# Eight-core attention and feed forward: the third part of the rows projected among attention, the last part tile by tile, one block with shared buffers

### What does this kernel compute?

```python
x = x + attn(layernorm(x))      # 4 x 4096 x 2048, 16 heads of 128, 4 key/value groups, causal
                                #   att = 50*tanh(q.k/sqrt(128)/50); softmax; y @ Wo.T + bo
x = x + ffn(layernorm(x))
def ffn(x):                     # router of 8 experts, top 2, rank 8 corrections
    w    = top2(sigmoid(x @ W_router))                        # normalised
    gate = x @ W_gate + x@sA@sB/8 + sum_e w_e * x@A_e@B_e/8   # W_gate, W_up: 2048 x 5504
    up   = x @ W_up   + ... same form
    h    = silu(gate) * up
    return h @ W_down + ... same form                         # W_down: 5504 x 2048
```

### What was edited?

Blocks M and E become one. The rows are now four parts of four tiles. Parts 0 and 1 each keep their own pass of gate, up and down. Part 2 is projected, normalised and routed among the attention slots, and parts 2 and 3 share the third pass after attention. Part 3's first three y tiles are transposed among the last 14 slots, and its projection, normalisation and transposes follow tile by tile, with the first gate step of part 2 in between; there ScalarE does the normalisation. The weights of `o` are now read once for each of the parts 2 and 3. The x loads of a part come before its y loads, the bias is loaded into the four `xr` buffers and added by VectorE, and the ring has 6 slots throughout. The hidden values of the last pass lie in the buffers of keys, values and queries.

```diff
-def stage_order(st, NF):
-    o = [("E", "load", st, 0, 0), ("W", 6)]
-    for k in range(st.ntl):
+def part_order(pt):
+    o = [("E", "loadx", pt, 0, 0)] + [("E", "loady", pt, k, 0) for k in range(2)] + [("W", 6)]
+    for k in range(4):
         for h in range(2):
-            o += [("P", "ytr", st, k, h), ("E", "ytr", st, k, h)]
+            o += [("P", "ytr", pt, k, h), ("E", "ytr", pt, k, h)]
+        if k < 2:
+            o.append(("E", "loady", pt, k + 2, 0))
+    o += [("E", "bias", pt, k, 0) for k in range(4)]
...
+def last_part_orders(pt, ps):
+
+    early = [("E", "loady", pt, k, 0) for k in range(2)]
+    for k in range(3):
+        for h in range(2):
+            early += [("P", "ytr", pt, k, h), ("E", "ytr", pt, k, h)]
+        if k == 0:
+            early.append(("E", "loady", pt, 2, 0))
...
+    late = [("E", "loady", pt, 3, 0)] + proj(0, range(4), range(3))
+    for h in range(2):
+        late += [("P", "ytr", pt, 3, h), ("E", "ytr", pt, 3, h)]
+    late += proj(0, range(4), [3]) + proj(1, range(4), range(4)) + proj(2, range(4), range(4))
+    fill = [x for x in gate_order(ps, 0, 0)]
+    for k in range(4):
+        late += proj(3, range(4), [k]) + [("E", "ln", pt, k, 0)]
+        if k >= 2:
+            late += norm_tr(k - 2)
+    late += fill[0:4] + norm_tr(2) + fill[4:] + norm_tr(3)
+    return early, late + route_order(pt) + gate_order(ps, 0, 1)
...
+                if kind == "loadx":
+                    if p.n < 3:
+                        for i in range(4):
+                            if r0:
+                                s.wait_ge(ost[i], 4 * q0)
+                            s.dma_start(B.xr[i][:], bo[None, i * 512:(i + 1) * 512].broadcast_to([128, 512])) \
+                                .then_inc(ldbo, 16)
+                    if r0:
+                        s.wait_ge(fap, r0)
+                        s.wait_ge(ftr, 2 * r0)
+                        for k in range(4):
+                            s.wait_ge(xst[k], 16 * p.n)
+                        if p.n < 3:
+                            s.wait_ge(dmm, q0)
...
+                    for k in range(4):
+                        s.dma_start(p.x1(k), xp[2 * (r0 + k) * 128:(2 * (r0 + k) + 1) * 128, 0:C]) \
+                            .then_inc(ldx1, 16)
...
-                    if w == first[st] + nr:
-                        p.wait_ge(ldx1, 16 * (st.r0 + st.ntl))
-                        for k in range(st.ntl):
-                            p.dma_start(st.x1(k), bo[None, :].broadcast_to([128, C]),
-                                        accum_op=ALU.add).then_inc(ldbo, 16)
...
+                def h_last(f, a, b):
+                    src, f0 = ((kf, 0), (vt, 16), (qe, 32))[min(f // 16, 2)]
+                    o = (f - f0) * 1024
+                    return src[:, o + a:o + b]
...
+                order = part_order(parts[0]) + pass_order(passes[0], NF) + part_order(parts[1]) \
+                    + pass_order(passes[1], NF) + part_order(parts[2])
+                order.insert(order.index(("P", "rt", parts[2], 0, 0)), ("E", "loadx", parts[3], 0, 0))
+                toks = [("A", n) for n in range(A0)] + weave(order, A0, NS - 14)
+                toks += [("A", n) for n in range(NS - 14, NA)]
+                early, late = last_part_orders(parts[3], passes[2])
+                at = toks.index(("A", NS - 14))
+                toks = toks[:at] + early + toks[at:] + late
+                for k in range(4):
+                    toks.insert(toks.index(("A", NS - 12 + 3 * k)) + 1, ("E", "bias", parts[3], k, 0))
+                for m in range(1, NF):
+                    toks += gate_order(passes[2], m, 0) + gate_order(passes[2], m, 1)
+                toks += down_order(passes[2], NF)
...
-        sE = ExitStack()
-        with sE:
-            B = Bufs(sE, "e", 8, 1024)
...
```

More of the change, by code:

```diff
@@ L59, in ring_order, with __init__ @@
[L59 to L65, removed]
-    return w
-def stage_order(st, NF):
-    o = [("E", "load", st, 0, 0), ("W", 6)]
-    for k in range(st.ntl):
+class Part:
+    def __init__(self, n, x1, rows, yT, ydst, lnT, ldst, rhs):
+        self.n = n
+        self.r0 = 4 * n
+        self.x1 = x1
+        self.row = rows
+        self.yT = yT
+        self.ydst = ydst
+        self.lnT = lnT
+        self.ldst = ldst
+        self.rhs = rhs
+        self.col = 512 if n == 3 else 0
@@ new lines, with __init__, part_ring, pass_ring @@
+class Pass:
+    def __init__(self, n, parts, h, down_banks):
+        self.n = n
+        self.parts = parts
+        self.ne = len(parts)
+        self.ntl = 4 * self.ne
+        self.r0 = parts[0].r0
+        self.e0 = parts[0].n
+        self.h = h
+        self.db = down_banks
+def part_ring(pt):
+    return [("o", pt, cb, s) for cb in range(4) for s in range(4)], [("agu", pt, i, 0) for i in range(2)]
+def pass_ring(ps, NF, first=0):
+    w = []
+    for m in range(first, NF):
+        w += [("g", ps, m, 0), ("u", ps, m, 0)]
+    w += [("ad", ps, i, 0) for i in range(2)]
+    w += [("d", ps, cb, s) for cb in range(4) for s in range((NF + 4) // 4)]
+    return w
@@ L80, in stage_order @@
                 if s == 3:
[L81 to L85, removed]
+                    o.append(("E", "o", pt, cb, k))
+    o += [("W", 4), ("E", "sq", pt, 0, 0), ("E", "ln", pt, 0, 0), ("W", 2)]
+    for k in range(4):
+        if k < 3:
+            o.append(("E", "ln", pt, k + 1, 0))
         for h in range(2):
-            o += [("P", "ltr", st, k, h), ("E", "ltr", st, k, h)]
+            o += [("P", "ltr", pt, k, h), ("E", "ltr", pt, k, h)]
@@ L88, in stage_order, with route_order @@
         o.append(("W", 1))
-    for k in range(st.ntl):
-        o.append(("P", "rt", st, k, 0))
-    o.append(("E", "rt", st, 0, 0))
+    return o + route_order(pt)
+def route_order(pt):
+    o = [("P", "rt", pt, k, 0) for k in range(4)] + [("E", "rt", pt, 0, 0)]
     for x in range(2):
[L93 to L98, removed]
@@ L99, in stage_order @@
-    for x in range(2):
[L100 to L111, removed]
+        o += [("P", "xa", pt, x, c) for c in range(4)]
@@ L112, in stage_order, with gate_order, down_order @@
+    o += [("P", "wt", pt, k, 0) for k in range(4)] + [("E", "wt", pt, 0, 0)]
+    return o + [("E", "xa", pt, x, 0) for x in range(2)]
+def gate_order(ps, m, e):
+    o = []
+    for x in range(2):
+        o += [("P", "gu", ps, (m, e, x), c) for c in range(4)]
+    return o + [("E", "gu", ps, m, e)]
+def down_order(ps, NF):
+    o = []
+    for e in range(ps.ne):
+        o += [("P", "rad", ps, e, c) for c in range(8)] + [("E", "rad", ps, e, 0)]
     for cb in range(4):
         for s in range((NF + 4) // 4):
-            for k in range(st.ntl):
-                o.append(("P", "d", st, (cb, s), k))
+            for k in range(ps.ntl):
+                o.append(("P", "d", ps, (cb, s), k))
@@ L116, in stage_order, with pass_order, proj, norm_tr @@
                 if s == (NF + 4) // 4 - 1:
-                    o.append(("E", "d", st, cb, k))
+                    o.append(("E", "d", ps, cb, k))
     return o
+def pass_order(ps, NF):
+    o = []
+    for m in range(NF):
+        o += gate_order(ps, m, 0)
+    return o + down_order(ps, NF)
+def last_part_orders(pt, ps):
[5 more added lines that the diff above has]
+            early.append(("E", "loady", pt, 2, 0))
+    def proj(cb, ss, ks):
+        o = []
+        for s in ss:
+            for k in ks:
+                o.append(("P", "o", pt, (cb, s), k))
+                if s == 3:
+                    o.append(("E", "o", pt, cb, k))
+        return o
+    def norm_tr(k):
+        o = []
+        for h in range(2):
+            o += [("P", "ltr", pt, k, h), ("E", "ltr", pt, k, h)]
+        return o
+    late = [("E", "loady", pt, 3, 0)] + proj(0, range(4), range(3))
+    for h in range(2):
+        late += [("P", "ytr", pt, 3, h), ("E", "ytr", pt, 3, h)]
[7 more added lines that the diff above has]
+    return early, late + route_order(pt) + gate_order(ps, 0, 1)
@@ L567, in ring_source, with gu_banks, ltr_bank, ytr_bank @@
                 return wd[a, b], 2048
-            def sp_ffn(s, st, kind, a, b, B):
-                r0 = st.r0
+            def gu_banks(ps, m, e):
+                if ps.ne == 1:
+                    return (FB[2], FB[3]) if m % 2 == 0 else (FB[0], FB[1])
+                if m == 0 and e == 0:
+                    return FB[0], FB[1]
+                o = (2, 3) if m == 0 else ((FB[2 * e], FB[2 * e + 1]) if m % 2 else (2 * e, 2 * e + 1))
+                return o
+            def ltr_bank(pt, i):
+                return i % 4 if pt.n == 3 else FB[i % 4]
+            def ytr_bank(pt, i):
+                return i % 2 if pt.n == 3 and i >= 6 else FB[i % 4]
+            def sp_ffn(s, p, kind, a, b, B):
+                r0 = p.r0
                 q0 = 4 * r0
                 def x1_chunk(i):
-                    cb, k = divmod(i, st.ntl)
+                    cb, k = divmod(i, p.ntl)
                     q = q0 + i
@@ L580, in x1_chunk @@
```

(158 more changed lines are left out.)

359 lines of the change are left out of this document (139 added, 220 removed).

### Where does the old version spend its time?

How to read it: one execution, slowest core, us unless ns; L and a number is a source line. 1 busy time by engine, 2 the same in 40 slices (tenths; PEclk the granted TensorE clock), 3 DMA queues, 4 the chain that set the end, 5 groups by cost and what they waited for, 6 DMA issues and landing times. The chain is left out here.

```text
span 3808.7 us, 58663 instructions; the slowest of 8 cores (3761.7 to 3808.7 us)
## 1 busy us (share of the span) xinstructions
PE 3357.8 (88%) x18983; PEld 1636.0 (43%) x19348; DVE 1005.6 (26%) x2090; ACT 1592.5 (42%) x3386; POOL 297.7 (8%) x576
## 2 busy tenths in 40 slices
PE   1999996698999998977999999946799999999887
PEld 0444443344444444444444444423344444444333
DVE  0777884233222111113111110101431111110000
ACT  0755444766666665656666666620000000000000
POOL 0100000010000000000000000001000000000000
PEclk8999997598999999989999999977889999999998
DMA  9423213284666667784666667768524343434663
GB/s 171 140 71 88 75 47 77 91 149 110 113 115 114 105 111 137 134 196 102 113 105 114 105 109 124 138 148 184 153 48 83 71 82 72 81 68 74 116 116 85
DMA packets 118143, 412.73 MB, mean 108 GB/s; under 512 B 13664, under 2 KB 26592, under 8 KB 106848
## 3 DMA queue, kind: packets, MB, share of 16 engines
q0 software_dynamic: 67968, 271.78, 43.3%
q1 hardware_dynamic: 49888, 137.17, 11.8%
HBM read 613.54 MB, written 50.33 MB: 174 GB/s over the span
## 5 line engine op out<-in xcount | busy, mean ns | idle before, releaser
L982 ACT ACTIVATE tsb<-pb 128x512 f32<-128x512 f32 x1088 | 649.5, 597 | 626.9 <-PE pb L1064 545.3
L992 ACT ACTIVATE esb<-tsb 128x512 bf16<-128x512 f32 x1088 | 676.6, 622 | 14.3 <-DVE tsb L1013 14.3
L1080 PE MATMUL pb<-vt,esb 128*128 128x129 bf16 x4352 | 436.0, 228 | 84.5 <-ACT esb L992 50.9
L1080 PEld LDWEIGHTS pb<-vt,esb 128*128 128x128 bf16 x4352 | 298.9, 100 | 433.3 <-issue 360.2
L1064 PE MATMUL pb<-qb,kf 128*128 128x512 bf16 x1031 | 410.2, 401 | 18.7 <-DVE vsb L1043 9.3
L456 PE MATMUL pb<-wqb,lnT 128*128 128x512 bf16 x1000 | 229.7, 379 | 1.3
L1013 DVE TENSOR_TENSOR tsb<-tsb,cmsk 128x512 f32<-128x512 f32 x128 | 88.0, 689 | 403.1 <-ACT tsb L982 383.4
L456 PE MATMUL pb<-wkb,lnT 128*128 128x512 bf16 x502 | 118.8, 388 | 67.2 <-ACT lnT L325 66.6
L1064 PEld LDWEIGHTS pb<-qb,kf 128*128 128x128 bf16 x1088 | 111.1, 102 | 134.2 <-issue 24.8
L332 ACT ACTIVATE junk<-pb 128x128 bf16<-128x128 f32 x384 | 100.8, 277 | 160.0 <-PE pb L456 159.5
L648 ACT ACTIVATE tg0e<-pb 128x512 f32<-128x512 f32 x43 | 25.7, 597 | 304.1 <-PE pb L855 304.1
(11 more groups left out here) (319 smaller groups left out, 4599.1 us busy)
## 6 DMA issues: line engine op xcount, KB each, us to landing
xb<-xp SPq DMA_DIRECT2D x32, 1024.0 KB, 6.7
ring3m<-wgu POOLq DMA_DIRECT2D x36, 544.0 KB, 5.8
ring4m<-wgu POOLq DMA_DIRECT2D x34, 544.0 KB, 6.0
ring0m<-wgu POOLq DMA_DIRECT2D x34, 544.0 KB, 6.2
ring1m<-wgu POOLq DMA_DIRECT2D x34, 544.0 KB, 6.0
ring2m<-wgu POOLq DMA_DIRECT2D x34, 544.0 KB, 5.6
ring1m<-wd POOLq DMA_DIRECT2D x18, 512.0 KB, 6.6
ring2m<-wd POOLq DMA_DIRECT2D x18, 512.0 KB, 6.3
```

Source lines behind the costliest of these rows:

```text
L982: a.activation(tsb[n % 3][:], pb[SBK[n % 2]][:, 0:512], ACT.Tanh, scale=SCALE_IN).then_inc(tnh, 1)
L992: a.activation(esb[n % 6][:], tsb[n % 3][:], ACT.Exp, scale=50.0).then_inc(ex, 1)
L1080: y = t.matmul(pb[PVB[h // 2]][:, (h % 2) * 130:(h % 2) * 130 + 129], esb[n % 6][:, h * 128:(h + 1) * 128], vt[:, kc * 520 + g * 130:kc * ...
```

### How fast was the old version?

| what | value |
|---|---|
| runs, us | 3812.76 and 4240.82 |
| profiled execution: time, span of the slowest core | 3810.5 us, 3808.7 us |
| spans of the eight cores | 3761.7 to 3808.7 us |
| granted TensorE clock, mean of each core | 0.940 to 0.946 |
| PE busy | 3357.8 us (88%) |
| ACT busy | 1592.5 us (42%) |
| DVE busy | 1005.6 us (26%) |
| tanh and exp of one slot | 597 and 622 ns, 1088 times each |

### What was expected?

TensorE was taken to bound the kernel, with only its idle time at the block boundary to gain: -125 + 38 + 16 + 6 + 10 + 5 = -50 us, from 3812 to about 3762 us, 3705 to 3815 us in 8 cases of 10.

### What happened to the run time?

Faster: a run takes 0.88% less time than it did.

| | before | changed |
|---|---|---|
| median of all runs, us | 3817.32 (10 runs) | 3804.62 (11 runs) |
| lowest, us | 3807.57 | 3775.05 |
| span of the profiled execution, slowest core | 3808.7 | 3773.5 |
| spans of the cores | 3761.7 to 3808.7 | 3737.2 to 3773.5 |

The ratio is 0.9912, with a 95% interval of 0.9885 to 0.9938: faster by 0.9%, some 34 us. About half of the changed kernel's runs had a die at a lower clock; every ratio here compares undisturbed runs, so the two medians, which hold the disturbed ones, show less.

A forecast was written before the change was run, and what follows sets the result against it.

The forecast's parts named there:

- busy 97% of the woven stretches and of the last block: After 700 us TensorE bounds the kernel nearly everywhere, so moving projection into attention gains nothing by itself.
- The boundary: At the block boundary, TensorE's 87.8 us for y, 30.9 us for normalisation and 8 us of clock nearly vanish: about -125 us.
- The third part's stalls among attention: In attention, the third part stalls 14 us for y and 16 us around normalisation; with the clock some +38 us.
- the last 14 attention slots with little other work for TensorE: At attention's end, these slots have little filler and run at ScalarE's pace: +6 us.
- y behind 4 MB of x: In attention, y loads queue behind 4 MB of x, 8 us more each for second and third part: +16 us.
- The last part's weights: In the last part a ring slot feeds 16 matmuls instead of 32, doubling DMA share to 0.86: +10 us.
- its router: In the last part, the router is exposed: +5 us.
- its clock terms: Slower clock: an estimated 8 us won at the boundary, and a share of the third part's +38 us in attention.

### Why was the prediction right, and what it had wrong?

The forecast was 3762 us, 50 us faster than before. The measured ratio of 0.9912 [0.9885, 0.9938] is 34 us faster, 24 to 44 us by its interval, so the gain was overrated by about half; five of the changed kernel's runs took 3775 to 3781 us. The direction and the core of the mechanism hold: TensorE bounds both kernels, its work is unchanged, and only its idle time at the block boundary could be won. That it was busy 97% of the woven stretches and of the last block was put too high: it was so in most of attention (389 of 400 us), but 86% where the second stage starts and 87% over the whole last block. Term by term:

- **The boundary, forecast -125 us for waits and clock together.** Waits for y there fell from 87.8 to 2.1 us and those for normalisation, routing and weights from 35.2 to 12.9 us: -108 us. The size was near, but the cause was only partly right. The prediction put the 87.8 us down to y tiles queueing behind eight x loads. The first two tiles stood ahead of x in the queue, though, and TensorE waited 24.9 us for them; 40.0 us were behind x alone, and 22.8 us behind x and the accumulating bias DMAs, which the prediction did not mention. With these DMAs left out of the kernel before, the wait was 63.7 us and the kernel 25 us faster (ratio 0.9934 [0.9910, 0.9958]). With y also ahead of x in the last block it was 40.1 us and 50 us faster (0.9869 [0.9840, 0.9899]). So, taken away in this order, each was worth some 24 us of waits on the slowest core (18 and 27 us as a mean over the eight cores: 84.1, 65.7, 38.6), and 40 us remain, 20.6 of them for the first tile.
- **The third part's stalls among attention, forecast +38 us (14 for y, 16 around its normalisation, 8 for the clock), and the last 14 attention slots with little other work for TensorE, +6 us.** Around the normalisation and in the last slots TensorE waited 20.2 us for exp, against 22. For y it waited 22.2 us: the 14 and the 8 of the next term. What the clock cost there was not measured apart.
- **y behind 4 MB of x, forecast 8 us more for each of the second and third part.** The second part waited 23.9 instead of 14.2 us. The first part, which the sum left out, waited 18.6 instead of 10.6 us.
- **The last part's weights, +10 us, and its router, +5 us.** The DMA share did double (0.80), but TensorE waited only 3.2 us for the ring of weight buffers: this term was too large. Before the router it waited 7.0 us.
- **Not in the sum:** waits for VectorE's evacuation in the down steps, 44.4 us before and 58.8 us after. These are the slowest core of each kernel. Over the eight cores they lie between 24.5 and 44.4 us before (mean 35.8) and between 30.5 and 58.8 us after (mean 44.9), so part of the 14 us is which core came last. VectorE itself waited there for x to be loaded back from memory, 112.3 us before and 116.8 us after, and 87.7 us on the changed kernel's fastest core, where TensorE waited the 30.5 us. Why TensorE waited longer here than before was not tried and stays open.

In waits alone, the forecast was -102 us at the boundary (with weights and router), +30 for y in attention and +22 for exp; its clock terms cancel. Measured were -108, +40 and +22, and +14 for the evacuation that it left out: 19 us less gain in waits, where the time had 16 us less. That the forecast came so near the time is in part luck: the boundary gave 6 us more than the sum allowed, which offset part of the 10 us for y and the 14 us for the evacuation.

**The main cause** of the measured gain: TensorE's waits at the boundary, for y tiles and for the normalisation, fell from 123 to 15 us, and of these 108 us 77 us came back elsewhere. The two moves that give the change its name did little of it one by one. With the third part put back behind attention the kernel still had a ratio of 0.9931 [0.9912, 0.9951], 7 us from the changed one. With the last part projected whole and then normalised it had 0.9896 [0.9869, 0.9924], no measurable difference. The kernel before with its accumulating DMAs left out, and nothing in their place, had 0.9934, so getting rid of those DMAs alone brings 25 us, against 34 us for the whole change; that their share is the same inside the changed kernel was not measured separately. Merging the two blocks was not tried alone either, nor the ring of 6 slots; of the 40 us for y that the block boundary kept without those DMAs and with y first, the merged kernel has 2.1 us left.

**What kept the gain small** is, for nearly half of the 77 us, the order of SyncE's queue. The changed kernel puts the bias and 4 MB of x ahead of all y tiles in three parts, where the kernel before had the first two y tiles ahead of x. TensorE needs y first. With y ahead of x in the changed kernel the ratio was 0.9821 [0.9801, 0.9841], 35 us better: the y waits fell from 66.8 to 21.1 us and 20.2 us came back as waits for x. The 77 us also hold 22 us more waiting for exp and the 14 us for the evacuation.

Both causes fit what the Trainium skill states on the page "DMA: Bandwidth & Descriptors". Its section "Queues, rings and completion order" says that each DMA engine consumes the descriptors of a queue's ring in order; the traces agree, since the waits for the same y loads fell by 45.7 us (66.8 to 21.1) and 23.6 us (63.7 to 40.1) once they were issued ahead of x. Its section "Issuing engines are not separate DMA queues" says that transfers of all issuing engines run on the same 16 DMA engines and interleave; the traces agree too, as y loads in SyncE's queue came sooner without GpSimd's accumulating DMAs (waits of 63.7 instead of 87.8 us).

### What carries over to other kernels?

Before weaving a stage into another to hide its start, read what the first instruction of that stage waits for, and put that transfer first in its queue: here such an order was worth 35 us in one kernel and 25 us in another, against 34 us for the whole restructuring. Price an accumulating DMA by what else is in flight: no wait of TensorE for one shows here, and still leaving them out took 18 to 24 us off its waits for the loads beside them. Work moved under a stage that the same engine bounds brings its own stalls along, and only idle time counts as won.

### What was unexpected of the hardware?

A broadcast accumulating DMA of 1 MB had a median of 30.1 us from issue to landing at the boundary of the kernel before, eight at a time, and 16.1 us in attention, four at a time. The rows of its DMA view, with the plain loads beside it (count, KB each, median us to landing):

```profile
hb<-xp SPq DMA_DIRECT2D x8, 1024.0 KB, 13.1
hb<-bo POOLq DMA_DIRECT2D x8, 1024.0 KB, 16.1
hb_e<-xp SPq DMA_DIRECT2D x8, 1024.0 KB, 39.8
hb_e<-bo POOLq DMA_DIRECT2D x8, 1024.0 KB, 30.1
hb<-yd SPq DMA_DIRECT2D x8, 512.0 KB, 9.1
hb_e<-yd SPq DMA_DIRECT2D x8, 512.0 KB, 12.6
```

The plain 1 MB loads of x went up likewise, from 13.1 to 39.8 us, so a median that long doesn't need the accumulation: both kinds went up where eight were issued at once. What part of it is the turn behind the others of the eight, no run separates.

The block boundary had a price that putting y first did not remove. In the kernel before with the accumulation left out and y first, TensorE waited 20.6 us for the first y tile, until 2530.2 us, so it had stopped at 2509.6 us. The load was issued at 2520.0 us, behind the last stores and the change of blocks: about half of the wait was over before the load began.

```profile
2520.00 37.45 SPq L591 DMA_DIRECT2D hb_e<-yd  x8
...
2530.23 1.87 PE L780 MATMUL pb<-idb,hb_e 128*128 128x128 bf16 x16 [20.62 <-DMA hb_e<-yd]
```

In the kernel before TensorE was busy 3.73 us of the stretch from 2520 to 2560 us, and the granted clock there was 0.50, half of full speed (1.2 instead of 2.4 GHz). It was 0.54 and 0.70 in the next two stretches and 1.00 again from 2640 us on.

```profile
2520.00:2560.00 40.00, 3.73 (x32) 3.26 (x32) 4.90 (x10) 0.00 (x0) 4.22 (x8) 0.50 0.87 200
```
